# A macaron block (expert feed-forward, Mamba scan, expert feed-forward) on one core: top-two chain and w experts moved to other slots, one Silu, a softplus without a branch

### What does this kernel compute?

```python
def ffn(x, gate_w, lb_bias, w1, w2, cfc, cproj):          # 8 experts, 2 chosen per token
    logits = x @ gate_w.T
    _, idx = top_k(logits + lb_bias, 2)
    w = sigmoid(take_along_axis(logits, idx)); w = w / (sum(w) + 1e-6)
    we = one_hot(idx) weighted by w                        # (tokens, 8)
    moe = einsum('ned,ne->nd', square(relu(x w1)) w2, we)
    return moe + square(relu(x @ cfc.T)) @ cproj.T

def mamba(x, ...):                                         # inner width 256, 16 states, 4 taps
    xb, z = split(rmsnorm(x) @ in_proj_w.T)
    u = silu(causal_conv(xb, conv_w) + conv_b)
    dt_low, B, C = split(u @ x_proj_w.T)                   # 16, 16, 16
    dt = softplus(dt_low @ dt_proj_w.T + dt_proj_b)
    h_t = exp(dt_t * A) * h_{t-1} + dt_t * u_t * B_t       # for 256 channels x 16 states
    y = sum_n(h * C) + u * D
    return rmsnorm((y * silu(z)) @ out_proj_w.T + x)

x = x + 0.5 * ffn(layernorm(x)); x = x + mamba(layernorm(x)); x = x + 0.5 * ffn(layernorm(x))
```

### Which lines change?

- The 18 steps of the top-two chain (`top2`) go from slots 11 to 13 to slots 15 to 17; the square root of the weights to 17, the masked result to 18.
- The w experts go from slots 19 to 28 (down products 20 to 30) to slots 22 to 30 (23 to 31), their last transpose and final add from slot 31 to slot 1 of the next iteration. The x experts start at slot 1 instead of 3.
- The weight rows of both sets of experts are made by one group of four products of 16 rows in slot 19, read and stored together, in place of two groups of 8 rows (slots 14 and 29). The broadcasts of the x weights are spread behind the w experts' reads.
- The convolution's eight tap products stand in slots 15 and 16 (before: 16 to 19), and the two z products move from 27 and 28 to 15 and 16, into another PSUM bank. One Silu over 2,048 columns (u and z, both halves) replaces four Tanh of 512 columns and four VectorE products.
- Softplus: Exp, Ln, two Squares over 1,024 columns on ScalarE and two VectorE operations over 1,024 columns replace, for each half, Exp, Ln, Square, Identity, Square on ScalarE, two VectorE and two GpSimd operations of 512 columns (a comparison against 0.25 and a minimum among them).
- The loop over pairs of iterations is written out.

```diff
-        U_OUT, U_OT, U_T, U_GATE, U_SWT, U_MM, U_FIN = 0, 1, 2, 3, 4, 5, 14
-        UG_T, UG_GATE, UG_SWT = 0, 1, 2
-        UX_MM, UX_FIN, UY_T, UY_X, UY_DTL, UY_DT, UY_B, UY_C, UY_Z = 0, 9, 10, 11, 13, 14, 16, 17, 18
-        X_FIN = 12
-        X_E = (3, 4, 5, 6, 7, 8, 9, 10, 11)
-        X_D = (4, 6, 6, 8, 8, 9, 10, 11, 12)
-        Y_LN, Y_NORM, Y_XM, Y_T = 12, 13, 14, 15
-        Y_TAP = ((16, 16, 17, 17), (18, 19, 19, 19))
-        Y_SIG, Y_U, Y_XP = (17, 19), (19, 20), 21
-        Y_DT, Y_LG, Y_SP, Y_MIN, Y_SPLIT = (21, 23), (22, 24), (23, 24), (24, 27), (25, 28)
-        Y_B, Y_C, Y_Z, Y_ZS, Y_SZ = 25, 26, (27, 28), (28, 30), (29, 31)
+        U_OUT, U_OT, U_T, U_GATE, U_MM, U_FIN = 0, 1, 2, 3, 4, 13
+        UG_T, UG_GATE = 0, 1
+        UX_MM, UX_FIN, UY_T, UY_XZ, UY_DTL, UY_DT, UY_B, UY_C = 0, 9, 10, 11, 13, 14, 16, 17
+        X_FIN, X_STACK = 11, 2
+        X_E = (1, 2, 4, 5, 6, 7, 8, 9, 10)
+        X_D = (2, 4, 5, 6, 7, 8, 9, 10, 11)
+        Y_LN, Y_NORM, Y_XM, Y_T = 11, 12, 13, 14
+        Y_TAP = ((15, 15, 15, 15), (16, 16, 16, 16))
+        Y_Z, Y_SILU, Y_XP = (15, 16), 16, 19
+        Y_DT, Y_EX, Y_LG, Y_TM, Y_HI = (20, 21), 21, 22, 24, 25
+        Y_DT2, Y_DTU, Y_SPLIT = (24, 24), (25, 26), (26, 27)
+        Y_B, Y_C = 23, 24
         W_Y1, W_OUT, W_OT, W_R, W_MS, W_X2 = 2, 3, 4, 5, 5, 6
-        W_ST, W_NORM, W_T, W_SWT, W_FIN = 8, 8, 9, 14, 31
-        W_E = (19, 20, 22, 23, 24, 25, 26, 27, 28)
-        W_D = (20, 22, 23, 24, 25, 26, 27, 28, 30)
-        G_LN, G_NORM, G_T, G_GATE, G_BIAS, G_SWT = 4, 5, 7, 8, 8, 29
-        GATE, TOP, TOP_SQRT, TOP_END = 10, 11, 13, 14
+        W_ST, W_NORM, W_T, W_SWT, W_FIN = 8, 8, 9, 19, 1
+        W_E = (22, 23, 24, 25, 26, 27, 28, 29, 30)
+        W_D = (23, 24, 25, 26, 27, 28, 29, 30, 31)
+        G_LN, G_NORM, G_T, G_GATE, G_BIAS = 4, 5, 7, 8, 8
+        GATE, TOP, TOP_SQRT, TOP_END = 10, 15, 17, 18
...
-            iteration(7, 1, ("w",))
-            side(8, 0, ("w",))
+            for n in range(NB):
+                iteration(n, n % 2, ("w",) * (n >= 1) + ("x",) * (n < NB - 1) + ("g",) * (n < NB - 2))
+            side(NB, 0, ("w",))
+        def finished(k, n):
+            if k == W_FIN and n >= 2:
+                return n - 2
+            if k == NT - 1 and n == NB:
+                return n - 1
+            return None
...
+            def store_weights(n, parts):
+                first_row = 0 if "w" in parts else E
+                last_row = 2 * E if "g" in parts else E
+                sp.wait_ge(swT_ok, n + 3)
+                sp.dma_start(w_dram[first_row:last_row], swT[0:last_row - first_row, :]).then_inc(w_stored, 16)
+                sp.wait_ge(w_stored, n * 16 + 48)
...
-            def weight_rows(c):
+            def weight_rows(parts):
                 for a in range(TT):
-                    last = pe.matmul(bank["w"][0:E, a * P:(a + 1) * P], sw[:, {"w": 0, "x": TT}[c] + a, :], ident[:],
-                                     start=True, stop=True)
-                return last
+                    if "w" in parts and "g" in parts:
+                        last = pe.matmul(bank["w"][0:2 * E, a * P:(a + 1) * P], sw[:, a, :], ident[:], start=True, stop=True)
+                    else:
+                        last = pe.matmul(bank["w"][0:E, a * P:(a + 1) * P], sw[:, a, slice(0, E) if "w" in parts else slice(E, 2 * E)], ident[:],
+                                         start=True, stop=True)
+                last.then_inc(rows_ok, 1)
...
-                    pe.wait_ge(swT_ok[c], m + 1)
+                    pe.wait_ge(swT_ok, m + (4 if c == "w" else 1))
...
+                if k == W_SWT and ("w" in parts or "g" in parts):
                     pe.wait_ge(sw_ok, n + 3)
                     if "w" in parts:
-                        pe.wait_ge(relu_ok["w"], mw + 1)
-                    else:
+                        pe.wait_ge(ex_ok["w"], mw + 1)
+                    if "g" in parts:
                         pe.wait_ge(ex_ok["x"], mg + 1)
-                    weight_rows("x").then_inc(full["g"], 1)
-                if "w" in parts and k == W_FIN:
-                    pe.wait_ge(oT_ok["w"], mw + 1)
-                    read = (swT_ok["x"], mg + 1) if "g" in parts else (relu_ok["w"], mw + 1)
-                    untranspose("w", read, oT)
+                    weight_rows(parts)
...
+                    for h in range(HV):
+                        if k == Y_Z[h]:
+                            if h == 0:
+                                pe.wait_ge(xmT_ok, m + 1)
+                            else:
+                                pe.wait_ge(zc_ok, m * HV + h)
+                            pe.matmul(pAcc[:], inzT[:, h * P:(h + 1) * P], xmT[:], start=True, stop=True).then_inc(zfull_ok, 1)
                     if k == Y_XP:
-                        pe.wait_ge(u_ok, m * HV + HV)
-                        project((xc_ok, m * HV + HV), [xpT[:, h, :] for h in range(HV)],
-                                [u_[1 - p][h][:] for h in range(HV)])
+                        pe.wait_ge(xz_ok, m * HV + HV)
+                        project((silu_ok, m + 1), [xpT[:, h, :] for h in range(HV)], [u_[1 - p][h] for h in range(HV)])
...
-            def read_swT(c, signal, use, m):
-                act.wait_ge(full[signal], use + 1)
-                act.activation(swT[c], bank["w"][0:E, :], ACT.Copy).then_inc(swT_ok[c], 1)
+            def read_swT(n, parts):
+                rows = 2 * E if "w" in parts and "g" in parts else E
+                act.wait_ge(rows_ok, n + 3)
+                act.activation(swT[0:rows, :], bank["w"][0:rows, :], ACT.Copy).then_inc(swT_ok, 1)
...
-                            act.wait_ge(full["x"], use_x(m, UY_X + h) + 1)
-                            act.activation(xc[h][:], bank["x"][:], ACT.Identity, bias=conv_b[:, h:h + 1], scale=0.5).then_inc(xc_ok, 1)
-                        if k == Y_SIG[h]:
-                            act.wait_ge(xc_ok, m * HV + h + 1)
-                            act.activation(th[h][:], xc[h][:], ACT.Tanh).then_inc(thu_ok, 1)
+                            act.wait_ge(full["x"], use_x(m, UY_XZ + h) + 1)
+                            act.activation(xz[:, h, :], bank["x"][:], ACT.Identity, bias=conv_b[:, h:h + 1]).then_inc(xz_ok, 1)
                     for h in range(HV):
                         if k == Y_Z[h]:
-                            act.wait_ge(full["x"], use_x(m, UY_Z + h) + 1)
-                            act.activation(sz[1 - p][h][:], bank["x"][:], ACT.Copy, scale=0.5).then_inc(z_ok, 1)
-                        if k == Y_ZS[h]:
-                            act.wait_ge(z_ok, m * HV + h + 1)
-                            act.wait_ge(pq_ok, m * HV + HV)
-                            act.activation(th[2 + h][:], sz[1 - p][h][:], ACT.Tanh).then_inc(thz_ok, 1)
+                            act.wait_ge(zfull_ok, m * HV + h + 1)
+                            act.activation(xz[:, HV + h, :], pAcc[:], ACT.Copy).then_inc(zc_ok, 1)
+                    if k == Y_SILU:
+                        act.wait_ge(xz_ok, m * HV + HV)
+                        act.wait_ge(zc_ok, m * HV + HV)
+                        if later(m - 1):
+                            for h in range(HV):
+                                act.wait_ge(yg_ok[h], m - 1)
+                        act.activation(uz[1 - p][:], xz[:], ACT.Silu).then_inc(silu_ok, 1)
+                        act.preload_act_table_set("natural_log_exp_and_others")
...
                     for h in range(HV):
                         if k == Y_DT[h]:
                             act.wait_ge(full["x"], use_x(m, UY_DT + h) + 1)
-                            act.activation(ab[h][:], bank["x"][:], ACT.Abs, bias=dtb[:, h:h + 1]).then_inc(abs_ok, 1)
-                            act.activation(rl[h][:], bank["x"][:], ACT.Relu, bias=dtb[:, h:h + 1]).then_inc(rl_ok, 1)
-                            act.wait_ge(abs_ok, m * HV + h + 1)
-                            act.activation(ab[h][:], ab[h][:], ACT.Exp, scale=-1.0).then_inc(ex1_ok, 1)
-                        if k == Y_LG[h]:
-                            act.wait_ge(ex1_ok, m * HV + h + 1)
-                            act.activation(dt_[h][:], ab[h][:], ACT.Ln, bias=1.0).then_inc(lu_ok, 1)
-                            act.activation(th[h][:], ab[h][:], ACT.Square, bias=l1p[:, 0:1]).then_inc(pu_ok, 1)
-                            if later(m):
-                                act.wait_ge(sz_ok, m * HV)
-                            act.activation(th[2 + h][:], ab[h][:], ACT.Identity, bias=l1p[:, 2:3], scale=L1P_1).then_inc(pz_ok, 1)
-                            act.wait_ge(pu_ok, m * HV + h + 1)
-                            act.activation(th[h][:], th[h][:], ACT.Square, bias=l1p[:, 1:2],
-                                           scale=L1P_4 ** 0.5).then_inc(pv_ok, 1)
+                            act.activation(ab[:, h, :], bank["x"][:], ACT.Abs, bias=dtb[:, h:h + 1]).then_inc(ab_ok, 1)
```

(128 more changed lines are left out.)

99 lines of the change are left out of this document (48 added, 51 removed).

### Where does the old version spend its time?

How to read it: one execution, slowest core, us unless ns; L and a number is a source line. 1 busy time by engine, 2 the same in 40 slices (tenths; PEclk the granted TensorE clock), 3 DMA queues, 4 the chain that set the end, 5 groups by cost and what they waited for, 6 DMA issues and landing times. The chain is left out here.

```text
span 997.1 us, 9653 instructions
## 1 busy us (share of the span) xinstructions
PE 748.7 (75%) x2336; PEld 320.1 (32%) x2336; DVE 785.8 (79%) x1394; ACT 511.0 (51%) x961; POOL 485.7 (49%) x380
## 2 busy tenths in 40 slices
PE   1565786688698969968698859885997689758827
PEld 1221232234233423323333423332433333223312
DVE  0441787789989997979899997999799988998632
ACT  1226543755287536835386537753684358524312
POOL 0002643783359435944368435943496347745400
PEclk9987596769799979989899979998998989767858
DMA  4200600060204102240206011320214020302001
GB/s 133 96 12 0 169 1 11 0 170 0 77 21 138 43 1 96 51 131 0 96 0 179 1 55 41 117 64 1 85 43 137 0 86 19 76 0 86 12 27 68
DMA packets 32964, 58.39 MB, mean 59 GB/s; under 512 B 6064, under 2 KB 15504, under 8 KB 32912
## 3 DMA queue, kind: packets, MB, share of 16 engines
q1 hardware_dynamic: 31760, 56.15, 19.0%
q10 hardware_dynamic: 1152, 1.70, 0.5%
HBM read 38.70 MB, written 2.36 MB: 41 GB/s over the span
## 5 line engine op out<-in xcount | busy, mean ns | idle before, releaser
L1012 POOL TENSOR_TENSOR pS<-hS,Crep 128x512 f32<-128x512 f32 x256 | 333.9, 1309 | 347.4 <-DVE hS L763 346.6
L763 DVE TENSOR_TENSOR_SCAN hS<-pA,bS 128x512 f32<-128x512 f32 x256 | 309.6, 1210 | 21.4 <-ACT pA L563 20.8
L395 PE MATMUL pA<-stk,rep_sel 128*128 128x512 f32 x256 | 163.5, 640 | 120.3 <-DVE hS L763 120.2
L563 ACT ACTIVATE pA<-pA,a_neg 128x512 f32<-128x512 f32 x256 | 165.9, 651 | 88.7 <-PE pA L395 87.5
L755 DVE TENSOR_TENSOR bS<-pU,Brep 128x512 f32<-128x512 f32 x256 | 172.7, 675 | 25.9 <-PE pU L404 22.1
L599 ACT ACTIVATE hid<-tS 128x512 f32<-128x512 f32 x144 | 90.6, 629 | 138.4 <-DVE tS L872 131.3
L376 PE MATMUL pAcc<-hid,w2T 128*128 128x512 f32 x288 | 146.2, 599 | 1.0 <-ACT hid L599 1.0
L395 PEld LDWEIGHTS pA<-stk,rep_sel 128*128 128x128 f32 x256 | 54.3, 212 | 245.6 <-DVE hS L763 208.2
L404 PE MATMUL pU<-stk,rep_sel 128*128 128x512 f32 x256 | 115.1, 450 | 3.6 <-DMA stk<-lo 3.6
L372 PE MATMUL bank_x<-xnT_x,w1T 128*128 128x512 f32 x144 | 82.5, 656 | 7.4 <-DVE tS L872 6.6
L412 PE MATMUL pY<-pS,sum_sel 128*32 128x512 f32 x512 | 80.6, 706 | 3.5 <-POOL pS L1012 3.5
(11 more groups left out here) (149 smaller groups left out, 958.1 us busy)
## 6 DMA issues: line engine op xcount, KB each, us to landing
wbc<-w_dram_x SPq DMA_DIRECT2D x32, 512.0 KB, 5.5
wbc<-w_dram_w SPq DMA_DIRECT2D x32, 512.0 KB, 5.4
stk<-hi SPq DMA_DIRECT2D x64, 128.0 KB, 2.4
stk<-lo SPq DMA_DIRECT2D x64, 128.0 KB, 2.4
x_in<-in_x SPq DMA_DIRECT2D x8, 256.0 KB, 6.5
out<-x SPq DMA_DIRECT2D x8, 256.0 KB, 3.5
hS<-in_rep_sel ACTq DMA_DIRECT2D x2, 256.0 KB, 7.0
w1T<-in_w1T ACTq DMA_DIRECT2D x2, 256.0 KB, 8.4
```

The costliest lines, as they stand in the source:

```text
L395: pe.matmul(pA[k % 2][:], rep_sel[:, s, :], stk[0][h][:, q, :], start=True, stop=True).then_inc(dtrep_ok, 1)
L563: act.activation(pA[k % 2][:], pA[k % 2][:], ACT.Exp, scale=a_neg[:, k:k + 1]).then_inc(dA_ok, 1)
L763: dve.tensor_tensor_scan(hS[k % 4][:], pA[k % 2][:], bS[k % 4][:], 0.0, ALU.mult, ALU.add).then_inc(h_ok, 1)
L1012: pool.tensor_tensor(pS[k % 8][:], hS[k % 4][:], Crep[p][:], ALU.mult).then_inc(p_ok, 1)
```

### What were the times without the change?

| | before |
|---|---|
| median time of 3 executions | 1003.67 us |
| lowest, highest | 1000.5, 1006.36 us |
| span of the profiled execution | 997.1 us |
| VectorE (DVE) busy | 785.8 us, 79% |
| TensorE (PE) busy, weight loads (PEld) | 748.7 us, 75%; 320.1 us, 32% |
| ScalarE (ACT) busy | 511.0 us, 51% |
| GpSimd (POOL) busy | 485.7 us, 49% |
| mean granted TensorE clock | 0.875 |
| first and last scan instruction start | 111.1 us, 936.4 us |

### What was expected?

The prediction took VectorE to bound the kernel where the change acts. From 1003.7 us it took 45 us for VectorE work removed and added 4 us given back: 963 us, range 938 to 988 us.

### Did it help?

The edit cost 1.9% of the run time.

| | before | after |
|---|---|---|
| median time | 1002.09 us (4 executions) | 1021.68 us (4 executions, 1020.08 to 1022.07) |
| ratio to before | | 1.0192, 95% interval 1.016 to 1.0224 |
| span of the profiled execution | 997.1 us | 1020.1 us |
| mean granted TensorE clock | 0.875 | 0.866 |
| start of the first and the last scan | 111.1 and 936.4 us | 117.1 and 959.0 us |

What follows compares the result with a forecast made beforehand.

Steps and rivals of the forecast that it cites:

- Step one: Where the change acts, VectorE bounds the kernel: busy for 109.7 us in 120, TensorE for 99.7 us.
- Step two: Eight VectorE operations (10.6 us) go, two (4.2 us) come: 6.4 us less an iteration, 45 us over seven.
- Step three: VectorE waits once at the Silu's loads, TensorE releases some scans late: net 0.6 us an iteration, 4 us in all.
- The loop counted as nothing: Writing out the loop over pairs of iterations was given no effect on the time.
- The slower case it named: w weights made in slot 19 arrive late, VectorE waits 8 us more in seven iterations: 1019 us; slower 0.07.

### Why was the prediction wrong?

**The main cause of the outcome.** The change gathers ScalarE's side work into long runs between two of the scan's exponentials, which stand in the same queue. The costliest run is the Silu of 1.91 us with a table load of 1.28 us on each side. With Copy in place of the Silu, and so without the two loads, the changed kernel took 992.4 us instead of 1021.7, 29.3 us less. That is as much as the change had lost against the old kernel with its loop written out (992.5 us). In the trace ScalarE gives no exponential for 8.8 us there, VectorE waits 3.7 to 4.7 us for it in each iteration, and TensorE, busy for 0.12 us of 5.2 us meanwhile, then runs at a granted clock of 0.52. VectorE's scan waited 60.4 us in all for its exponential, against 20.8 us before. A second run, the Ln and two Squares of 1,024 columns of the new softplus, costs less: without the Squares the kernel took 1009.7 us, 12.0 us less. The two are not the whole account. The eight VectorE operations that the change takes out were worth 22.8 us when they were left out of the old kernel, so more was given back than the net 29 us, and part of it is not assigned to any cause.

**Step one, that VectorE bounds the kernel where the change acts: wrong in most of it.** The prediction read VectorE's 109.7 busy us in 120 as a bound for the whole iteration, with TensorE's 99.7 us behind it. With the eight VectorE operations left out and nothing moved, the kernel took 969.7 us against 992.5, so 69.9 us less of VectorE work (785.6 - 715.7 us) gave 22.8 us. The two operations near the convolution gave nearly their whole length, 2.1 us of 2.2 an iteration. The six in the slots of the w experts (8.4 us) gave 0.6 us; TensorE is busy there for 30.0 us of 32.6 and ScalarE for 28.3 us, and in the one iteration without w experts the same slots became 3.9 us shorter. The busy share was an average over stages with different bounds, and the removed work lay mostly where VectorE was not the one.

**Step two, the count of work: right for the operations counted, too high for the engine.** Eight operations of 10.6 us an iteration went, and the two new ones took 3.2 us against 4.2 forecast. VectorE's busy time fell by 38.7 us, not by 51 (8 x 6.4), as some operations that stayed ran longer at their new places: the scaling of the Mamba block's layer norm 15.5 us in all instead of 8.8, one comparison of the top-two chain 9.0 us instead of 3.5.

**Step three, 0.6 us given back per iteration: the term that turned the sign.** An iteration (the mean of five) takes 110.0 us, against 106.7 us in the old kernel with its loop written out, so 6.4 us of work less became 3.3 us more, and some 9.7 us were given back where 0.6 us were forecast. The prediction named the two loads around the Silu and that no exponential can run meanwhile, but judged the wait to be like that at the Tanh before, and said of ScalarE that it doesn't set the end. It does there: without the two loads an iteration lost 3.7 us, 2.7 us of it in the one slot where both stand in a row before one exponential, behind a wait of 2.7 us for the convolution, and 1.0 us in the slot of TensorE's weight rows and projection behind it. In the kernel before with its loop written out, four loads an iteration, 40.3 us of ScalarE, were worth 7.0 us: one of them held the scan up by its own 1.3 us, the others stood apart, and 0.9 us was lost again in later slots. In the changed kernel half as many loads were worth 29.3 us, more than their own 20.5 us. TensorE's lower clock is only in part the loads' doing: without them it was 1.00 over the projection in two of seven iterations and 0.56 to 0.60 in the other five. The Trainium skill (ScalarE: Activation LUTs, What ACT_TABLE_LOAD costs) has 1283 ns for a load and about 1380 ns of drain beside it. The trace agrees with the first; of the second it shows nothing here, as the load starts 0.06 us after the read before it ended (503.16 to 503.22) and the Silu right behind the load.

**The loop counted as nothing: wrong.** The old kernel with its loop written out took 992.5 us, 12.5 us less than in its own form beside it. Without that help the change would, by these two times, have shown the full 29 us.

**The slower case it named: near in time by luck, wrong in mechanism.** It gave 1019 us if the w weights came late. From 150 to 900 us of the trace VectorE waits for no broadcast of weights, and the slots of the w experts became 2.1 us shorter (33.3 to 31.2 us). And with the chain, the weight rows and the w experts back in their old slots the changed kernel took 1068.7 us, so that these moves spared 47 us: the chain gives VectorE work beside ten products of TensorE in two slots.

Of the time lost, 6 us lie ahead of the first scan (111.1 to 117.1 us), where all is one chain: the weight rows and the Silu over u and z stand before the x projection, which starts at 86.7 us instead of 83.4, and the softplus over both halves lets nothing of the first half go ahead. No run took this part alone; without the two loads the first scan came at 115.9 us, and without the Squares at 115.3 us.

What stays open: the largest waits of VectorE that no run took away are 2.2 us an iteration for the x experts' last transpose (slot 11), for which it did not wait while the top-two chain stood beside it, 1.4 us for an exponential behind a copy that waited for GpSimd (slot 29), and 1.2 us for the first product of the x experts (slot 1).

### What carries over to other kernels?

Where one engine serves a short recurring step of a pipeline and long side work from one queue, count the longest run between two of the short steps, not the busy time: half as many table loads cost four times as much when they stood in a row before one exponential. And before a busy engine's work is cut, ask stage by stage which wait ends last there; leaving the work out in place is a quick run that shows what it is worth at most.

### What did the runs show of the hardware?

- A hold on one engine can have a second price on TensorE: busy for 0.12 us of 5.2 us, it then had a granted clock of 0.52 for 5.6 us of full work, and four projection records took 3.19 us, against 1.95 us at a clock of 1.00 in the same iteration without the table loads. Taking the loads away did not always spare it: in the next iteration the projection took 3.23 us at 0.60.
- Writing the loop out brought the time down by 12.5 us; two of the loop's four iterations had been 109.5 and 109.2 us long, against 106.4 and 106.6 us then. At the edge between its two turns VectorE had stood still for 3.35 us with no wait that the profile shows.
- The first of two VectorE operations of 1,024 columns over the same operands took 1.93 us and the second 1.23 us, in every iteration of the window; which transfer or engine stood beside the first was not tried.
